# Feed-forward of an attention and expert layer: one stage for both sequences, weights held in SBUF, norms and routing inside its blocks

**Profiler page.** The page is one execution under the profiler, slowest core; times in us unless marked ns, Lnnn a source line. Parts: engine busy times, 40 slices in busy tenths (PEclk is TensorE's granted clock), DMA queues, the critical chain, the costliest instruction groups (busy, mean ns, idle before and its releaser), DMA issues.

```text
span 7018.2 us, 66104 instructions; the slowest of 8 cores (6639.7 to 7018.2 us)
## 1 busy us (share of the span) xinstructions
PE 4631.4 (66%) x21870; PEld 1966.6 (28%) x21870; DVE 1648.6 (23%) x3296; ACT 1710.2 (24%) x3060; POOL 1811.3 (26%) x2024
## 2 busy tenths in 40 slices
PE   1945544766631945544776636888887878887888
PEld 1411111322210411111222212334343434343343
DVE  4112126011155112126011152121221112121222
ACT  1254551111111245541111111211121212121121
POOL 0011100100010001100100015555555455555554
PEclk9955557888865955557988858999998989898999
DMA  5199943655544199943655633131314313131310
GB/s 134 28 112 112 111 53 84 96 78 84 88 99 129 22 110 110 111 62 84 96 81 84 93 91 126 34 131 32 133 32 131 129 34 129 32 130 32 129 39 12
DMA packets 372805, 602.79 MB, mean 86 GB/s; under 512 B 170366, under 2 KB 301566, under 8 KB 352640
## 3 DMA queue, kind: packets, MB, share of 16 engines
q0 software_dynamic: 345984, 512.65, 41.8%
q1 hardware_dynamic: 21744, 68.45, 3.0%
q10 hardware_dynamic: 4752, 17.45, 0.8%
HBM read 1923.29 MB, written 238.83 MB: 308 GB/s over the span
## 4 chain that ended last, share of the span: by engine, by line
PE 49%; DMA 11%; ACT 10%; issue 8%; DVE 8%; another core or an unknown queue 7%; DVEq 3%; ACTq 2%; POOL 1%; POOLq 1%; SPq 0%
PE pb L986 14%; PE pb L1006 9%; PE pb L715 5%; PE pb L703 5%; DMA w2b<-w 4%; ACT expE L539 3%; DMA w1b<-w 3%; PE pb L452 3%; PE pb L511 3%; PE pb L518 3%; ACT expO L541 3%; ACTq L549 2%; PE pb L457 2%; DVE wrow L563 1%
## 5 line engine op out<-in xcount | busy, mean ns | idle before, releaser
L986 PE MATMUL pb<-wup,xgT 128*128 128x512 bf16 x6248 | 1507.5, 396 | 66.9 <-issue 53.4
L884 POOL DMA_INDIRECT wup<-wub_hbm,widx x781 | 775.5, 993 | 514.9 <-remote 238.4
L986 PEld LDWEIGHTS pb<-wup,xgT 128*128 128x128 bf16 x6248 | 620.2, 101 | 810.1 <-issue 193.4
L1006 PE MATMUL pb<-wdn,hT 128*128 128x512 bf16 x3124 | 730.4, 392 | 11.7 <-ACT hT L1021 8.2
L715 PE MATMUL pb<-w2b,h1T 128*128 128x512 bf16 x2048 | 507.9, 409 | 187.0 <-DMA w2b<-w 161.6
L1057 DVE TENSOR_TENSOR h_tm<-silu,pb 128x512 bf16<-128x512 f32 (+1 forms) x426 | 273.2, 642 | 1329.5 <-PE pb L986 506.2
L1032 ACT ACTIVATE silu<-pb 128x512 f32<-128x512 f32 (+1 forms) x426 | 239.1, 562 | 1419.9 <-PE pb L986 959.2
L703 PE MATMUL pb<-xn2T,w1b 128*128 128x512 bf16 x2048 | 489.9, 403 | 102.4 <-DMA w1b<-w 91.3
L1006 PEld LDWEIGHTS pb<-wdn,hT 128*128 128x128 bf16 x3124 | 307.6, 101 | 371.3 <-issue 55.9
L890 POOL DMA_INDIRECT wdn<-wdb_hbm,widx x284 | 281.8, 992 | 470.6 <-PE pb L1006 389.1
L525 PE MATMUL pb<-wrow,ones 1*64 1x512 bf16 (+1 forms) x256 | 76.7, 580 | 461.3 <-DVE wrow L563 461.3
(11 more groups left out here) (164 smaller groups left out, 5296.1 us busy)
## 6 DMA issues: line engine op xcount, KB each, us to landing
wub_hbm<-w_up POOLq DMA_DIRECT2D x176, 512.0 KB, 18.4
w1b<-w POOLq DMA_DIRECT2D x64, 1024.0 KB, 10.3
w2b<-w POOLq DMA_DIRECT2D x128, 512.0 KB, 5.9
wdb_hbm<-w_dn POOLq DMA_DIRECT2D x88, 512.0 KB, 18.5
x0t<-x SPq DMA_DIRECT2D x64, 512.0 KB, 6.6
x0u<-x ACTq DMA_DIRECT2D x32, 512.0 KB, 3.5
r_hbm<-rS SPq DMA_DIRECT2D x32, 512.0 KB, 2.8
wup<-wub_hbm,widx POOLq DMA_INDIRECT x781
```

What stands on the lines that cost most here:

```text
L884: g.indirect_dma_start(wup[c][:], None, wub_hbm, IndirectOffsetOnAxis(widx[:, NWC * b + c:NWC * b + c + 1], 0), bounds_check=bc_wu, oob_is ...
L986: i = t.matmul(psb[n % 4][:], xT[:, 128 * kk:128 * kk + 128], wup[c][:, 512 * kk:512 * kk + 512], start=(kk == 0), stop=(kk == 7))
L1006: i = t.matmul(psb[4 + half][:], hT[:, 128 * kk:128 * kk + 128], wdn[2 * half + kk // 11][:, 512 * (kk % 11):512 * (kk % 11) + 512], start ...
```

**Old kernel.**

| | us |
|---|---|
| median of 3 runs | 7043.06 |
| the runs | 6989.75, 7043.06, 7272.65 |
| profiled execution | 7019.76 |
| its span (core 1, the slowest) | 7018.2 |
| spans of cores 0 to 3 | 6920.4 to 7018.2 |
| spans of cores 4 to 7 | 6639.7 to 6729.6 |
| PE busy | 4631.4 (66%) |
| DVE, ACT, POOL busy | 1648.6, 1710.2, 1811.3 |

**Task.**

```python
def _L0_attn_ref(hidden_states, ...):              # [16, 2048, 1024]
    x = layernorm(hidden_states, ln1_g, ln1_b)
    q, k, v = x @ wq + bq, x @ wk + bk, x @ wv + bv
    ctx = windowed_attention(q, k, v, 512)
    out = ctx @ wproj + bproj + hidden_states
    h = layernorm(out, ln2_g, ln2_b)
    h = gelu(h @ w1 + b1)                          # 1024 -> 4096
    h = h @ w2 + b2                                # 4096 -> 1024
    return h + out

def _L0_ffn_ref(x, router_w, Wg, Wu, Wd):          # 8 experts, 1024 -> 2816
    top_vals, top_idx = top_k(xf @ router_w.T, 2)
    top_w = softmax(top_vals)
    y_e = (silu(xf @ Wg[e].T) * (xf @ Wu[e].T)) @ Wd[e].T
    return sum over the two chosen e of top_w * y_e

x = _layernorm(x + _L0_attn_ref(x, ...))
x = _layernorm(x + _L0_ffn_ref(x, ...))
```

**Change tried.** The two feed-forward stages and the two routing stages become one stage of 8 blocks for both sequences, in which w1 and w2 (converted to bf16 in HBM beside the experts' weights) are read into SBUF once, and the projection stores its sums in HBM. Norm, transposes, logits, top two and scatter are issued between the blocks' matmuls. In the expert blocks GpSimd's requests for sums and output rows move between those for weights, and VectorE ends the former block after two products of the next. A line that is only "..." marks what is left out.

```diff
-        rS = place("rS", [128, NT * 1024], F32, W1)
-        o_bf = place("obf", [128, NT * 1024], BF16, W3)
+        base_t = [place(f"base{b}", [128, HID], F32, W1 + b * 4 * KB) for b in range(2)]
+        o_bf = [place(f"obf{b}", [128, HID], BF16, W1 + 8 * KB + b * 2 * KB) for b in range(2)]
...
+        w1s = place("w1s", [128, 8 * I_FFN], BF16, 0)
+        w2s = place("w2s", [128, 32 * HID], BF16, 64 * KB)
+        h1T = place("h1T", [128, 32 * 512], BF16, 128 * KB)
+        xn2T = place("xn2T", [128, 8 * 512], BF16, 160 * KB)
+        xn2 = [place(f"xn2{b}", [128, HID], BF16, 168 * KB + b * 2 * KB) for b in range(2)]
+        o_in = [place(f"o_in{b}", [128, HID], BF16, 172 * KB + b * 2 * KB) for b in range(4)]
+        rt = [place(f"rt{b}", [128, HID], F32, 180 * KB + b * 4 * KB) for b in range(3)]
+        x1b = [place(f"x1b{b}", [128, HID], BF16, 192 * KB + b * 2 * KB) for b in range(2)]
+        x1T = [place(f"x1T{b}", [128, HID], BF16, 196 * KB + b * 2 * KB) for b in range(2)]
...
+        NCF = 32
+        NCV = (NCF + NCU + NCD) // NSEQ
 
         def pool_att(g, s):
             for i in range(s * NCV, (s + 1) * NCV):
                 if i >= 4:
                     g.wait_ge(s_cv[i % 4], 16 * (i // 4))
-                dst, src, r = (wub2, w_up2, 128 * i) if i < NCU else (wdb2, w_dn2, 128 * (i - NCU))
+                if i < NCF:
+                    (dst, src), r = w12[i // 16], 128 * (i % 16)
...
+            for tt in range(NT):
+                b, n = tt % 2, s * NT + tt
+                sp.wait_ge(s_pev, 2 * n + 2)
+                sp.dma_start(out=base_hbm[128 * n:128 * n + 128, :], in_=base_t[b][:]).then_inc(s_pst[b], 16)
+                sp.dma_start(out=o_hbm[128 * n:128 * n + 128, :], in_=o_bf[b][:]).then_inc(s_pst[b], 16)
...
-        def pool_ffn(g, s):
-            for tb in range(NTB):
-                for c in range(8):
-                    n = (s * NTB + tb) * 8 + c
-                    if n >= 2:
-                        g.wait_ge(s_f1, 4 * (n - 1))
-                    g.dma_start(out=w1buf[c % 2][:].rearrange("p (kk i) -> p kk i", kk=8),
-                                in_=w1_v[:, :, 512 * c:512 * c + 512]).then_inc(s_w1[c % 2], 16)
-                for oh in range(2):
-                    for a in range(8):
-                        n = (s * NTB + tb) * 16 + oh * 8 + a
-                        if n >= 2:
-                            g.wait_ge(s_f2a, n - 1)
-                        g.dma_start(out=w2buf[a % 2][:].rearrange("p (kk o) -> p kk o", kk=4),
-                                    in_=w2_v[:, 4 * a:4 * a + 4, 512 * oh:512 * oh + 512]).then_inc(s_w2[a % 2], 16)
...
+        def act_ffn(a):
+            for c in range(8):
+                a.dma_start(out=w1s[:].rearrange("p (kk i) -> p kk i", kk=8)[:, :, 512 * c:512 * c + 512],
+                            in_=w1_v[:, :, 512 * c:512 * c + 512]).then_inc(s_w1[c], 16)
+            for c in range(8):
+                a.dma_start(out=w2s[:].rearrange("p (kk o) -> p kk o", kk=32)[:, 4 * c:4 * c + 4, :],
+                            in_=w2_v[:, 4 * c:4 * c + 4, :]).then_inc(s_w2[c], 16)
...
+            for n in range(4):
+                ln2_rows(n)
+            for k in range(NFB):
+                t.wait_ge(s_e2, 4 * (k + 1))
                 for ii in range(32):
-                    c, i4, pk = ii // 4, ii % 4, (ii + 1) % 4
-                    if i4 == 0:
-                        t.wait_ge(s_w1[c % 2], 16 * (4 * blk + c // 2 + 1))
-                    if ii < 4:
-                        if blk:
-                            t.wait_ge(s_f2ev, 8 * blk)
-                    else:
-                        t.wait_ge(s_ge, 32 * blk + ii - 3)
+                    n = 40 * k + ii
+                    if n >= 4:
+                        t.wait_ge(*ffn_bank(n - 4))
+                    if k == 0 and ii % 4 == 0:
+                        t.wait_ge(s_w1[ii // 4], 16)
                     for kk in range(8):
-                        i = t.matmul(psb[pk][:], w1buf[c % 2][:, 512 * kk + 128 * i4:512 * kk + 128 * i4 + 128],
+                        i = t.matmul(psb[n % 4][:], w1s[:, I_FFN * kk + 128 * ii:I_FFN * kk + 128 * ii + 128],
                                      xn2T[:, 512 * kk:512 * kk + 512], start=(kk == 0), stop=(kk == 7))
                     i.then_inc(s_f1, 1)
-                t.wait_ge(s_ge, 32 * (blk + 1))
-                for oh in range(2):
-                    if oh:
-                        t.wait_ge(s_f2ev, 8 * blk + 4)
-                    for a in range(8):
-                        t.wait_ge(s_w2[a % 2], 16 * (8 * blk + 4 * oh + a // 2 + 1))
-                        for ti in range(4):
-                            for k4 in range(4):
-                                kk = 4 * a + k4
-                                i = t.matmul(psb[ti][:], h1T[:, 512 * kk + 128 * ti:512 * kk + 128 * ti + 128],
-                                             w2buf[a % 2][:, 512 * k4:512 * k4 + 512],
-                                             start=(kk == 0), stop=(kk == 31))
-                        i.then_inc(s_f2a, 1)
...
+                    if k and ii == 1:
+                        logits(4 * k - 2)
+                    if k and ii == 3:
+                        x1_rows(4 * k - 1)
+                    if k and ii == 6:
+                        logits(4 * k - 1)
+                    if k and ii == 15:
+                        rank(k - 1)
+                for gi in range(8):
+                    ti, oh2, n = gi // 2, gi % 2, 40 * k + 32 + gi
+                    t.wait_ge(*ffn_bank(n - 4))
+                    for kk in range(32):
+                        if gi == 0 and kk % 8 == 0:
+                            t.wait_ge(s_ge, 32 * k + kk + 8)
+                        if k == 0 and gi == 0 and kk % 4 == 0:
+                            t.wait_ge(s_w2[kk // 4], 16)
+                        i = t.matmul(psb[n % 4][:], h1T[:, 512 * kk + 128 * ti:512 * kk + 128 * ti + 128],
+                                     w2s[:, HID * kk + 512 * oh2:HID * kk + 512 * oh2 + 512],
+                                     start=(kk == 0), stop=(kk == 31))
+                    i.then_inc(s_f2, 1)
+                    if gi < 4 and k + 1 < NFB:
+                        ln2_rows(4 * k + 4 + gi)
+                    if gi in (3, 5, 7):
+                        x1_rows(4 * k + (gi - 3) // 2)
+                    if gi in (4, 6):
+                        logits(4 * k + (gi - 4) // 2)
+            logits(NTA - 2)
+            x1_rows(NTA - 1)
+            logits(NTA - 1)
+            rank(NFB - 1)
...
+            def norm2(n):
...
+                v.tensor_scalar(xn2[n % 2][:], o_in[ti][:], mv2[:, 2 * ti:2 * ti + 1], rs2[:, ti:ti + 1],
+                                ALU.subtract, ALU.mult).then_inc(s_xn, 1)
+
+            def ln2_out(n):
+                v.wait_ge(s_t2, n + 1)
+                for kk in range(8):
+                    lo = 512 * kk + 128 * (n % 4)
+                    i = v.tensor_scalar(xn2T[:, lo:lo + 128], pbT[:, 128 * kk:128 * kk + 128], c_ln2[:, kk:kk + 1],
+                                        c_ln2[:, 8 + kk:9 + kk], ALU.mult, ALU.add)
+                i.then_inc(s_e2, 1)
+
+            def ffn_out(k, gi):
+                n, h = 4 * k + gi // 2, gi % 2
+                ap = rt[n % 3][:, 512 * h:512 * h + 512]
+                if h == 0:
+                    v.wait_ge(s_bs[n % 3], 16 * (n // 3 + 1))
+                v.wait_ge(s_f2, 8 * k + gi + 1)
+                v.tensor_tensor(ap, psb[(40 * k + 32 + gi) % 4][:], ap, ALU.add).then_inc(s_f2ev, 1)
+                v.drain()
+                v.bn_stats(bst[:, 6 * h:6 * h + 6], ap)
+
+            def ln3(n):
+                b = n % 2
+                v.drain()
+                v.bn_aggr(mv[b][:], bst[:])
+                v.drain()
+                v.tensor_scalar(var_e[b][:], mv[b][:, 1:2], EPS, None, ALU.add).then_inc(s_var3, 1)
+                v.wait_ge(s_rs3, n + 1)
+                v.tensor_scalar(rt[n % 3][:], rt[n % 3][:], mv[b][:, 0:1], rst[b][:],
+                                ALU.subtract, ALU.mult).then_inc(s_x1, 1)
+                if n >= 2:
                     v.wait_ge(s_xst[b], 16 * (n // 2))
                 v.drain()
+                v.tensor_copy(x1b[b][:], rt[n % 3][:]).then_inc(s_x1b, 1)
...
+            for k in range(NFB):
+                more = k + 1 < NFB
+                if k:
+                    x1_out(4 * k - 1)
+                    route(k - 1)
+                if more:
+                    stats2(k + 1)
+                    norm2(4 * k + 4)
+                    norm2(4 * k + 5)
+                for gi in range(8):
+                    ffn_out(k, gi)
+                    if gi % 2:
+                        ln3(4 * k + gi // 2)
+                    if more and gi < 4:
+                        ln2_out(4 * k + 4 + gi)
+                        if gi < 2:
+                            norm2(4 * k + 6 + gi)
+                    if gi in (3, 5, 7):
```

(185 more changed lines are left out.)

312 lines of the change are left out of this document (124 added, 188 removed).

**Outcome.** New time over old: 0.8759, so faster.

| | before | after |
|---|---|---|
| median, us | 7064.23 (6989.75 to 7272.65, 4 runs) | 6217.33 (6113.8 to 6445.67, 4 runs) |
| ratio, 95% interval | | 0.8759 (0.8487 to 0.9031) |
| profiled execution, us | 7019.76 | 6139.27 |
| its span and slowest core | 7018.2, core 1 | 6137.7, core 5 |
| spans of cores 0 to 3 | 6920.4 to 7018.2 | 5736.4 to 5857.1 |

The kernel is faster by 12%. Of the 880.5 us between the two spans, 804.3 us are gained before the first expert matmul and 76.2 us behind it.

What follows compares the result with a forecast made beforehand. No single engine was taken to bound the feed-forward and routing stretches; engines meet at stage ends. Replacing 1810 us by 1070 saves 740; less 50, plus 30, 720 us off 7030 gives 6310 us, range 6150 to 6460 us.

Steps and rivals of the forecast that it cites:

- The time at stake: Two feed-forward and two routing stretches: 1910 us held, about 100 us belonging to what follows, so about 1810 us.
- The new stage: Merged feed-forward and routing: 925 us matmuls, 65 transposes, about 10 logits, 70 weight arrival, first norm, last routing: 1070 us.
- That VectorE would just keep up: Feed-forward second product: VectorE has some 12 us of work in each 14.5 us token tile.
- That the gain lies in waits and not in traffic: Feed-forward: all 4096 matmuls stay, the wait for streamed weights goes, other work runs beside them; saving 740 us.
- Projection stores and added conversions: Projection storing 768 KB per tile charged 20 us a sequence; 32 added conversions at the end of attention charged 10 us.
- The credit for the expert blocks: Expert blocks: of TensorE's 212 + 128 us waits for VectorE's products, the new order was credited with only 30 us.
- The rival: Dense feed-forward granted 0.56 to 0.60 clock: 925 becomes some 1600 us, total near 7050; chances 0.03 within 2%, 0.01 slower.
- The sum: Whole kernel: 740 us saved, less 50 us charged, plus 30 us credited, net 720 us off 7030 us.

Runs made afterwards that it cites:

- the control: The changed kernel, unaltered, run once more on another chip beside two edited kernels; feed-forward stage 1040 to 1052 us.

**Why the prediction was right, and which term was mis-sized.**

**The main cause.** The kernel got 12% faster chiefly because TensorE is fed without gaps through one feed-forward stage: the two feed-forward and routing stretches took 1857 us on core 5 and their successor takes 1048 us. TensorE's idle time there fell from 771 to 119 us: before, it waited 252 us for pieces of w1 and w2, 350 us for VectorE ahead of the two norms' transposes and 99 us ahead of the ranks. Its busy time fell from 1086 to 929 us, mostly by the granted clock (0.80 to 0.95). With the new feed-forward alone (the expert blocks' orders put back) the slowest core had a span of 6196.6 us against 7018.2 us before, in a run of its own. How the 652 us of idle time divide is read from the waits; two parts were put back one at a time (below), the norm between the matmuls was not.

**The time at stake**, the feed-forward and routing stretches together, was put at 1810 us. It was 1857 us on core 5, with some 40 us between the last routing and the first expert matmul, which stay. Right.

**The new stage** was put at 1070 us, without that interval: it took about 1002 us (1048 less 46), 68 us less. The 4096 matmuls, put at 226 ns each and 925 us, took 903 us (220.6 ns; the 3.61 us for 16 matmuls that the price was taken from holds the run-in of a burst). The 64 groups of transposes and the logits, put at 75 us, had 41 and 11 us in their own groups; but groups of instructions overlap in time, and all that is not one of the 4096 matmuls added only 26 us to TensorE's busy time (929 less 903). Inside a stream of matmuls a group of transposes takes 0.61 us, not 1.01 us. Weights, first norm and last routing were 70 us and showed as 74 us of waits (119 us idle less 45 in front of the experts).

**That VectorE would just keep up**, with 12 us of work for each 14.5 us of a token tile in the second product, was wrong by a factor of two, on the safe side: in one second product (2746.5 to 2805.4 us, core 5) it was busy 25.7 of 58.9 us, or 6.4 us for each of four tiles, and over the stage 340 of 1048 us.

**That the gain lies in waits and not in traffic** was the argument, and it holds. With w1 and w2 read again for every block (178 GB/s in place of 53) the stage took 1046 to 1084 us, against 1040 to 1052 us for the control, and TensorE waited for no piece. An earlier run of the same kernel took up to 1241 us on two cores at a granted clock of 0.80, with no wait for a piece either; the cause of that clock is not shown. With w1 asked for only when TensorE was past the piece two before, as two buffers do, it took 1084 to 1102 us and TensorE waited 28 to 37 us for pieces. That is far from the 252 us before, whose pieces were float32 and landed after 10.1 us (median of w1) instead of 5.4 us: short lead and slow landing go together. With transposes, logits, top two, ranks and scatter taken out behind the blocks it took 1104 to 1151 us.

**Projection stores and added conversions** were charged with 20 us a sequence and 10 us. The projection of the first sequence grew from 78.3 to 82.1 us from first to last run of matmuls, and it began no later (1115.7 against 1119.4 us on core 5). So some 4 us a sequence and nothing, where 50 us were charged in all.

**The credit for the expert blocks** is the term that failed. The new orders of requests and of VectorE's work were credited with 30 us, because TensorE hardly waited for weights, and its 340 us of waits for VectorE's products were not ascribed to the order. Putting both orders back costs 106 us. Both reasons came from the slowest core's row. That core waited 13 us for the next expert's up weights, and its expert blocks took 2767 us. Core 6, whose expert blocks took 2343 us, waited 69 us for weights and 80 us for products; after the change a like core waited 23 and 33 us. On the four cores with the longest expert blocks the waits for products went from 283 to 340 us to 172 to 244 us, so most of them remain. What the orders took away sits where the expert changes: a wait of GpSimd for a scatter (27 us in one piece) held back the next weights, and a factor that GpSimd gives late held back VectorE's next product. GpSimd's order put back alone costs 71 us, with 79 us of waits for weights instead of 23; VectorE's alone 67 us, with 104 us of waits for its products instead of 33.

**The rival** was a dense feed-forward at 0.56 to 0.60 of the clock (the routing stretches that it was taken from show 0.58 and 0.60). The reverse came: in a control run all eight cores were granted 0.99 to 1.00 of 2.4 GHz over 890 us with TensorE busy 96 to 98% of them, where the gappy stages before had 0.80 in the mean, a mix of the levels of 1.2 and 2.4 GHz. That activity releases the clock is what the Trainium skill states (TensorE: Matmul & The Clock Gate, "What's actually happening"), and the trace agrees. It is not the whole of it: in the earlier run with the weights read again two cores, busy 97% of the 890 us, had 0.80.

**The sum** was a saving of 720 us. Between the profiled executions 880 us went: 804 before the first expert matmul and 76 behind it, between the slowest cores. All errors have one sign, so they did not cancel. The median of 6217 us lies 93 us below the 6310 us forecast and inside the range of 6150 to 6460 us, but the two quickest of the four executions, 6114 and 6139 us, lie just below that range: the forecast held with little room on that side.

**Open.** The four cores of one die took some 340 to 460 us longer in the expert blocks than the two quickest cores, before as after, with waits that the profile puts on "remote". Nothing was tried on it, though it sets the slowest core. Nor was it tried what the reading of float32 weights through GpSimd's queue, or the norm outside the matmuls, cost by itself.

**What to carry to other kernels.**

If TensorE waits in many short waits for streamed pieces, for transposes of a norm, for a small serial routing, price the stage as its matmuls at the rate of a long burst plus start and end; other work laid between the matmuls was nearly free here, with VectorE busy a third of the time. What mattered for weights is that each request had a lead longer than its landing, not that they stay. On a queue that is issued in order, no wait for a write-back should stand in front of the next requests, nor a small result that another engine needs behind a batch of them; such stalls hide in rare places (here the change of expert), so look at the longest wait and not at the steady block.

**What the runs showed of the hardware.**

- All eight cores ran a stage of dense matmuls at a granted clock of 0.99 to 1.00 for 890 us. The Trainium skill (TensorE: Matmul & The Clock Gate, Part 1) states that a die goes to 13/16 of the clock once three of its cores run dense matmuls; here that did not happen in this stage, and the measurement decides. In the expert blocks of that run two cores of a die stood at 0.90 in the mean, beside two of the same die at 0.99, all four with TensorE busy 96 to 98% of the time.
- In one other run, with w1 and w2 read again, two cores stood at 0.81 in each 100 us from 2600 to 3400 us of that stage, between the levels of 1.2 and 2.4 GHz, and their matmuls took 436 ns in the mean in place of 379; the other two cores of that die had 0.93 over 2510 to 3400 us. So a share near 13/16 occurred there, but not on the whole die.
- Sixteen requests of 1 MB each kept ScalarE's queue issuing for 32.4 and 22.7 us at the head of the new stage, so its first activation started 56 us after the first request, and TensorE, which had done 32 matmuls, waited 21.2 us for it. The same requests on the queue of an engine that does not compute there were not tried.
- An indirect scatter of 128 rows of 4 KB landed after 29 us when a new expert's weights were in the queue ahead of it and the DMA engines were busy 0.96 of the time; one block later, with the same expert and 0.17, the next one had landed within 4.1 us.
